# Attention over 32 images: a written-out order for the first six tiles, with GpSimd inverting the first four row sums

### Which function is being tuned?

```
h = group_norm(x, norm_w, norm_b)                    # 8 groups, eps 1e-5
qkv = einsum('bchw,oc->bohw', h, qkv_w) + qkv_b
q, k, v = split(qkv, 3)                              # q, v as (b, n, c), k as (b, c, n), n = 1024
attn = softmax(einsum('bqc,bck->bqk', q, k) * c ** -0.5)
h = einsum('bqk,bkc->bqc', attn, v), back to (b, c, h, w)
out = x + einsum('bchw,oc->bohw', h, proj_w) + proj_b
```

### Which lines change?

The first six tiles leave the loop and are written out one by one in the queues of all engines; the loop begins at slot 6 (FILL). In the written-out part the first piece of t is 256 columns wide, scores 0 to 2 come before the first value piece, the query terms of the first four tiles are made by products of one column, ScalarE sums half of image 0's statistics and all of image 1's, and the projection bias is folded without a row sum on VectorE. GpSimd makes the inverses of the first four row sums by a power and a product; VectorE goes on making the later ones. The values of half image H start at slot 4H + 6 for the first 32 halves and at 4H + 7 for the others; the end of the loop stays where it was. Two more filler products stand early in the start, and four fewer after the folded weights.

The core of the diff, with the preparation ahead of the first scores, the declarations and the parts of the loop that only change their form left out:

```diff
...
+    TERMS = 4
+    FILL = 6
...
+    START = [4 * H + (FILL if H < B else FILL + 1) for H in range(HALVES)]
+    END = START[-1] + 5
+    PARTS, RESULTS, STORES = {}, {}, {}
+    for H in range(HALVES):
+        for k, (c, part) in enumerate([(0, 0), (0, 1), (1, 0), (1, 1)]):
+            PARTS[START[H] + k] = (H, c, part)
+            if part == 1:
+                RESULTS[START[H] + k + 1] = (H, c)
+        if H % 2 == 1 and H < HALVES - 1:
+            STORES[max(START[H] + 4, SLOTS if H == HALVES - 3 else 0)] = H // 2
...
+    def schedule(b):
+        if b == 0:
+            return dict(t={7: [(1, 0, 0), (1, 1, 0)]}, stats={}, group=None, normalise=None, high={})
+        return dict(t={1: [(0, 0, 1)], 2: [(0, 1, 1)], 5: [(1, 0, 0)], 6: [(1, 1, 0)]}, stats={0: 0, 1: 1}, group=1,
+                    normalise=2, high={2: 0, 3: 1})
...
         def _(pool):
...
             inverse_deviation(0)
 
+
+            for g in range(GT):
+                pool.wait_ge(prob_ready, g + 1)
+                G.tensor_tensor(recip[:, g:g + 1], rowsum[:, g:g + 1], mone[:, :], ALU.pow).then_inc(recip_ready, 1)
+                pool.wait_ge(recip_ready, g + 1)
+                G.tensor_scalar(inverse[:, g:g + 1], recip[:, g:g + 1], PSCALE, None, ALU.mult).then_inc(inverse_ready, 1)
+            add_bias(0)
             for b in range(1, B):
                 inverse_deviation(b)
                 for h in range(2):
                     split_low(b, h)
-                if b == 1:
-                    add_bias(0)
...
         def _(act):
...
+            def channel_sum(n, x, scratch):
+                nc.scalar.activation(scratch, x, ACT.Copy, accum_out=xsum[:, n:n + 1]).then_inc(astep, 1)
+                act.wait_ge(astep, 3 * n + 1)
+                nc.scalar.activation(nmean[:, n:n + 1], xsum[:, n:n + 1], ACT.Copy, scale=-1.0 / N).then_inc(astep, 1)
+            def channel_square(n, c, x, scratch):
+                act.wait_ge(astep, 3 * n + 2)
+                nc.scalar.activation(chan[:, 2 * c:2 * c + 1], xsum[:, n:n + 1], ACT.Copy, scale=1.0 / N)
+                nc.scalar.activation(scratch, x, ACT.Square, bias=nmean[:, n:n + 1],
+                                     accum_out=xsquare[:, n:n + 1]).then_inc(astep, 1)
+                act.wait_ge(astep, 3 * n + 3)
+                nc.scalar.activation(chan[:, 2 * c + 1:2 * c + 2], xsquare[:, n:n + 1], ACT.Copy, scale=1.0 / N).then_inc(gstep, 1)
...
+            spare = [prob[:, GT - 2, :], prob[:, GT - 1, :]]
+            act.wait_ge(chan_clear, 1)
+            act.wait_ge(x0_loaded[0], 16)
+            channel_sum(0, ximg[:, 0, 0, :], norm32[:, 0, :])
+            channel_square(0, 0, ximg[:, 0, 0, :], norm32[:, 0, :])
+            act.wait_ge(x_loaded[1], 16)
+            channel_sum(1, ximg[:, 1, 0, :], spare[0])
             split_high0(0)
             act.wait_ge(factor_ready, 1)
             for k in range(CK):
                 nc.scalar.activation(m_hi[:, k, :], m_place(k), ACT.Copy, scale=fcols[:, 0, k:k + 1]).then_inc(mhi_ready, 1)
             split_high0(1)
-            act.wait_ge(piece_done, pieces["first",] + 1)
+            act.wait_ge(w2_done, 1)
+            nc.scalar.activation(w32[:, :, :], w2_place, ACT.Copy).then_inc(w32_ready, 1)
             act.wait_ge(tbias_ready, 1)
             for m in range(CK):
-                last = nc.scalar.activation(t_hi[:, 0, m, 0:P], bank_of("first")[:, m * P:(m + 1) * P], ACT.Identity,
-                                            bias=tbias[:, m:m + 1])
-            last.then_inc(piece_hi, 1)
+                act.wait_ge(piece_done, pieces["first", m] + 1)
+                nc.scalar.activation(t_hi[:, 0, m, 0:FIRST], ps_o[m][:, 0:FIRST], ACT.Identity,
+                                     bias=tbias[:, m:m + 1]).then_inc(piece_hi, 1)
             split_high0(2)
+            channel_square(1, 0, ximg[:, 1, 0, :], spare[0])
+            channel_sum(2, ximg[:, 1, 1, :], spare[1])
+            channel_square(2, 1, ximg[:, 1, 1, :], spare[1])
+            for m in range(CK):
+                t_high(0, m, 0)
+            exponent(0)
             act.wait_ge(factor_ready, 2)
             for k in range(CK):
-                nc.scalar.activation(w2_hi[:, k, 0:C], w2_place[:, k, :], ACT.Copy,
+                nc.scalar.activation(w2_hi[:, k, 0:C], w32[:, k, :], ACT.Copy,
                                      scale=fcols[:, 1, k:k + 1]).then_inc(w2hi_ready, 1)
-
-            for g in range(SLOTS + 1):
+            exponent(1)
+            v_high(0, 0)
+            probability_high(0)
+            exponent(2)
+            v_high(0, 1)
+            probability_high(1)
+            exponent(3)
+            for m in range(CK):
+                t_high(0, m, 1)
+            for k in range(2, GT):
+                probability_high(k)
+                v_high(0, k)
+            v_high(0, GT)
+            exponent(GT)
+            v_high(0, GT + 1)
+            probability_high(GT)
+            exponent(GT + 1)
+            v_high(0, FILL)
+            for h in range(2):
+                split_high(1, h)
...
         def _(dve):
...
+            dve.wait_ge(w32_ready, 1)
+            row_maxima(1, w32[:, :, :])
+            spread_largest(1, raw[:, 3 * CK + 1:])
             maximum(0)
+            dve.wait_ge(terms_done, 1)
+            V.tensor_scalar(dquery[:, 0:TERMS], bank_of("query_terms")[:, 0:TERMS], dconst[:, :], unscale[:, 0:1], ALU.add,
+                            ALU.mult).then_inc(dq_ready, 1)
+            top_logit(0)
+            logit_shift(0)
             scale_from(1)
             step(V.tensor_scalar(unscale[:, 1:2], quarter[:, 1:2], 1.0 / PSCALE, None, ALU.mult))
+            for m in range(CK):
+                t_low(0, m, 0)
+            maximum(1)
+            top_logit(1)
+            logit_shift(1)
             for k in range(CK):
                 dve.wait_ge(w2hi_ready, k + 1)
-                last = V.scalar_tensor_tensor(out=w2_lo[:, k, 0:C], in0=w2_place[:, k, :], scalar=fcols[:, 1, k:k + 1],
+                last = V.scalar_tensor_tensor(out=w2_lo[:, k, 0:C], in0=w32[:, k, :], scalar=fcols[:, 1, k:k + 1],
                                               in1=w2_hi[:, k, 0:C], op0=ALU.mult, op1=ALU.subtract)
             last.then_inc(w2_ready, 1)
             settle()
-
-            for g in range(END):
+            maximum(2)
+            top_logit(2)
+            logit_shift(2)
+            v_low(0, 0)
+            probability_low(0)
+            maximum(3)
+            top_logit(3)
+            logit_shift(3)
+            v_low(0, 1)
+            probability_low(1)
+            for m in range(CK):
+                t_low(0, m, 1)
+            for k in range(2, GT):
+                probability_low(k)
+                v_low(0, k)
+            query_term(0, GT)
+            maximum(GT)
+            top_logit(GT)
+            logit_shift(GT)
+            v_low(0, GT)
+            query_term(0, GT + 1)
+            maximum(GT + 1)
+            top_logit(GT + 1)
+            logit_shift(GT + 1)
+            invert(GT)
+            scale_inverse(GT)
+            v_low(0, GT + 1)
+            group_stats(1)
+            probability_low(GT)
+            normalise(1)
...
         def _(pe):
...
+            pe.wait_ge(w32_ready, 1)
             for m in range(CK):
-                last = t_product(bank_of("first")[:, m * P:(m + 1) * P], 0, m, slice(0, P))
-            last.then_inc(piece_done, 1)
-
-            for g in range(END):
+                to = slice(m * P, (m + 1) * P)
+                for k in range(CK):
+                    T.matmul(ps_x[1][:, P + m:P + m + 1], w32[:, k, to], cols[:, 8 + CK + k:9 + CK + k], start=(k == 0),
+                             stop=False)
+                for k in range(CK):
+                    last = T.matmul(ps_x[1][:, P + m:P + m + 1], wpt[:, k, to], cols[:, 4 + k:5 + k], start=False,
+                                    stop=(k == CK - 1))
+            last.then_inc(bout_done, 1)
+            pe.wait_ge(piece_lo, pieces["first", CK - 1] + 1)
+            half_scores(0, 0)
+            t_piece(0, 0, 0)
+            half_scores(0, 1).then_inc(scores_done, 1)
+            pe.wait_ge(dcol_ready, 1)
+            for k in range(TERMS):
+                at = slice(k * P, (k + 1) * P)
+                last = split_product(bank_of("query_terms")[:, k:k + 1],
+                                     lambda c: n_hi[:, 0, c, at], lambda c: n_lo[:, 0, c, at],
+                                     lambda c: w2_hi[:, c, C:VW], lambda c: w2_lo[:, c, C:VW], CK)
+            last.then_inc(terms_done, 1)
+            t_piece(0, 1, 0)
+            largest_everywhere(1)
+            scores(1)
+            scores(2)
+            for k in range(2):
+                v_piece(0, k)
+            scores(3)
+            for m in range(CK):
+                t_piece(0, m, 1)
+            for k in range(2, GT):
+                v_piece(0, k)
+            for g in range(GT, FILL):
+                scores(g)
```

(200 more changed lines are left out.)

52 lines of the change are left out of this document (30 added, 22 removed).

### What does the profiler show before the change?

The page is one execution under the profiler, slowest core; times in us unless marked ns, Lnnn a source line. Parts: engine busy times, 40 slices in busy tenths (PEclk is TensorE's granted clock), DMA queues, the critical chain, the costliest instruction groups (busy, mean ns, idle before and its releaser), DMA issues.

```text
span 1702.2 us, 23336 instructions
## 1 busy us (share of the span) xinstructions
PE 1686.5 (99%) x8548; PEld 840.8 (49%) x8548; DVE 1294.4 (76%) x2814; ACT 856.1 (50%) x1229; POOL 258.4 (15%) x164
## 2 busy tenths in 40 slices
PE   8899999999999999999999999999999999999999
PEld 4444445544444544544444544454454544444454
DVE  6877777777777787777777777877777777778764
ACT  3555545555455554455554455544555544555542
POOL 0211101111011111011111111110111110111100
PEclk8999999999999999999999999999999999999999
DMA  2656565555665555555566555555655556555555
GB/s 80 116 110 133 126 131 121 121 106 130 128 133 108 108 131 126 129 128 115 105 134 126 135 108 110 126 129 125 135 104 108 137 124 136 106 117 120 105 106 117
DMA packets 559363, 203.94 MB, mean 120 GB/s; under 512 B 541969, under 2 KB 542225, under 8 KB 559250
## 3 DMA queue, kind: packets, MB, share of 16 engines
q1 hardware_dynamic: 559104, 202.45, 56.1%
q10 hardware_dynamic: 146, 0.01, 0.0%
HBM read 34.61 MB, written 33.55 MB: 40 GB/s over the span
## 4 chain that ended last, share of the span: by engine, by line
PE 98%; DVE 1%; ACT 1%; issue 0%; DVEq 0%
PE ps_s L711 38%; PE ps_x L711 19%; PE ps_o L781 13%; PE ps_o L783 13%; PE ps_o L782 13%; PE ps_o L711 0%; DVE negmax L483 0%; ACT prob L365 0%; PE ps_s L804 0%; PE ps_x L697 0%; DVE t_lo L466 0%; PE ps_x L796 0%; PE ps_s L821 0%; ACT t_hi L356 0%; DVE norm L460 0%
## 5 line engine op out<-in xcount | busy, mean ns | idle before, releaser
L373 ACT ACTIVATE p_hi<-prob,inverse 128x1024 f16<-128x1024 f32 x256 | 294.0, 1148 | 401.8 <-DVE inverse L507 401.8
L365 ACT ACTIVATE prob<-ps_s,shift,unscale 128x1024 f32<-128x1024 f32 x256 | 308.2, 1204 | 259.0 <-DVE shift L496 259.0
L711 PE MATMUL ps_s<-n_hi,t_hi 128*128 128x512 f16 x1024 | 389.6, 380 | 5.6 <-DVE t_lo L466 2.5
L483 DVE TENSOR_REDUCE negmax<-ps_s 128x1 f32<-128x1024 f32 x256 | 312.3, 1220 | 108.3 <-PE ps_s L711 108.3
L711 PE MATMUL ps_s<-n_hi,t_lo 128*128 128x512 f16 x1024 | 389.5, 380 | 0.0
L711 PE MATMUL ps_s<-n_lo,t_hi 128*128 128x512 f16 x1024 | 389.4, 380 | 0.0
L781 PE MATMUL ps_o<-pt_hi,v_hi 128*128 128x512 f16 (+1 forms) x1024 | 387.2, 378 | 0.0
L782 PE MATMUL ps_o<-pt_lo,v_hi 128*128 128x512 f16 (+1 forms) x1024 | 387.2, 378 | 0.0
L783 PE MATMUL ps_o<-pt_hi,v_lo 128*128 128x512 f16 (+1 forms) x1024 | 387.2, 378 | 0.0
L512 DVE SCALAR_TENSOR_TENSOR p_lo<-prob,inverse,p_hi 128x1024 f16<-128x1024 f32 x256 | 327.8, 1280 | 1.2 <-ACT p_hi L373 1.2
L311 POOL TENSOR_TENSOR n_lo<-norm,n_hi 128x1024 f16<-128x1024 f32 x62 | 132.0, 2129 | 322.4 <-ACT n_hi L343 322.4
(11 more groups left out here) (112 smaller groups left out, 1717.9 us busy)
## 6 DMA issues: line engine op xcount, KB each, us to landing
ximg<-in_x SPq DMA_DIRECT2D x31, 1024.0 KB, 5.3
out<-ximg SPq DMA_DIRECT2D x31, 1024.0 KB, 4.8
pt_hi<-p_hi SPq DMA_TRANSPOSE x256, 3.0
pt_lo<-p_lo SPq DMA_TRANSPOSE x256, 3.1
ximg<-in_x SPq DMA_DIRECT2D x2, 512.0 KB, 5.5
out<-ximg SPq DMA_DIRECT2D x3, 256.0 KB, 3.6
wqk<-in_qkv_w SPq DMA_DIRECT2D x1, 512.0 KB, 4.3
wv<-in_qkv_w SPq DMA_DIRECT2D x1, 256.0 KB, 6.0
```

The source lines that it names most:

```text
L365: nc.scalar.activation(prob[:, j, :], ps_s[g % 2][:, :], ACT.Exp, bias=shift[:, j:j + 1], scale=unscale[:, 0:1], accum_out=rowsum[:, j:j + ...
L373: nc.scalar.activation(p_hi[:, j, :], prob[:, j, :], ACT.Copy, scale=inverse[:, j:j + 1]).then_inc(phi_ready, 1)
L483: V.tensor_reduce(negmax[:, g % GT:g % GT + 1], ps_s[g % 2][:, :], AX.X, ALU.max, negate=True).then_inc(max_ready, 1)
L711: last = T.matmul(dst, lhs(k), rhs(k), start=(n == 1), stop=(n == 3 * chunks))
```

### What were the times without the change?

| what | value |
|---|---|
| time, median of 3 runs | 1704.17 us (1703.62 to 1704.17) |
| profiled execution, its time and its span | 1703.9 us, 1702.2 us |
| TensorE busy | 1686.5 us, 99% of the span |
| VectorE busy | 1294.4 us, 76% |
| ScalarE busy | 856.1 us, 50% |
| GpSimd busy | 258.4 us, 15% |
| mean granted TensorE clock | 0.996 of full speed |

### What happened to the run time?

New time over old: 0.9939, so faster.

The changed kernel takes 1693.66 us (median of 6 runs, 1692.16 to 1694.64) against 1703.89 us (6 runs): a ratio of 0.9939, 95% interval 0.9926 to 0.9952, so 10.2 us less. The profiled execution took 1693.66 us, with a span of 1691.9 us against 1702.2 us before.

What follows compares the result with a forecast made beforehand. TensorE was taken to set the time from about 70 us on; of 7.8 + 6.8 = 14.6 us lost in the start about 4 stay, a gain near 10.5 us, giving 1694.0 us, between 1688.5 and 1700.0.

Steps and rivals of the forecast that it cites:

- the body is untouched, the gain lies in the start: Whole kernel: from about 70 us TensorE is full and its work almost unchanged; the start gains near 10.5 us.
- the wait of 3.5 us for the weights is covered: Start: scores 1 and 2 ahead of the first value tile cover TensorE's 3.5 us wait for the folded value weights' low half.
- image 1's statistics and normalisation leave VectorE's path between the first tiles: Start, between the first tiles: the new order moves this image 1 work off VectorE's path; no separate size given.
- values that begin a slot earlier give TensorE work sooner: Start: values begin at slot 6 instead of 7, giving TensorE work sooner; no separate size given.
- of 14.6 us of idle and half clock about 4 us stay: Start: 7.8 us idle TensorE plus up to 6.8 us of reduced clock; about 4 stay, a gain near 10.5 us.
- the three stretches that were summed: Between 20 and 60 us: idle TensorE of 4.61 + 0.31 + 2.86 us, reduced clock up to 2.5 + 2.6 + 1.7 us.
- 2 us of new waits around tiles 3 to 5: Start, around tiles 3 to 5: an estimated 2 us of new waits, part of the about 4 us that stay.
- 1.4 us for GpSimd's power and product on each of the first four tiles, hidden: First four tiles: inverses on GpSimd take some 1.4 us a tile, VectorE 0.3; priced at nothing because ScalarE does other work.
- 0.3 us for the one slot without values: Slot 134, the one slot without values: costs perhaps 0.3 us.
- The way to the other side: Values a slot earlier: 0.5 us transpose waits in 32 halves, 16 us against 10.5, 1709.7 us; slower by over 0.2%: 0.04.

### Why was the prediction right in its time, and where its terms were wrong?

The main cause, shown: the new order of the start keeps TensorE at work and at its full clock. Its largest part is that scores 1 and 2 stand ahead of the first value pieces. With the first two value pieces moved ahead of scores 1 (the kernel before had one there) and nothing else but the low half of their weights, the kernel took 1698.93 us instead of 1693.66: a wait of 3.26 us for the low half of the folded value weights, and about 2.7 us lost to half clock after it, in an execution of 1700.36 us. The other parts, each taken back alone, cost 4.4 us (image 1's statistics on VectorE, right ahead of the group statistics), 1.8 us (the first piece of t 1.92 us later) and 1.5 us (all values a slot later). These sum, with the 5.3 us, to 13.0 us, more than the 10.2 us gained. So they don't add up; how they share what they overlap in was not tried. The wider first piece of t, the query terms by products of one column and the new way of the projection bias were not taken back alone, so their shares stay open.

- Forecast: the body is untouched, the gain lies in the start. Right: at equal work TensorE is 10.5 us ahead by 63 us, and the spans differ by 10.3 us. After 80 us no wait of TensorE is recorded in either kernel.
- Forecast: the wait of 3.5 us for the weights is covered, image 1's statistics and normalisation leave VectorE's path between the first tiles, and values that begin a slot earlier give TensorE work sooner. Right: with the value pieces moved ahead, with the statistics back on VectorE, and with all values a slot later the kernel lost 5.3, 4.4 and 1.5 us. The normalisation is still VectorE's, but it now comes after tile 4's p_lo, at 51.91 us. That the statistics caused the 2.15 us wait for t_lo of the kernel before is read from its order of time; in the run they stood at a later place.
- Forecast: of 14.6 us of idle and half clock about 4 us stay. This step failed twice, in opposite directions, and the total came out because the errors cancel. The start before lost more than the three stretches that were summed: from the first piece of t on 10.1 us of waits, where the sum had 7.8, and about 6.0 us to half clock, where it had up to 6.8 (three stretches of 1.5, 2.9 and 1.6 us, read from the distances between the starts of matmuls against those at full clock), 16.1 us. The first piece itself starts at 16.07 us instead of 18.69, another 2.6 us that the sum did not have (one execution each; in the five variants that did not move it, it stood at 15.80 to 16.75 us). In exchange about 8 us stay, not 4: 5.8 us of waits, 1.6 us of half clock and 0.6 us of query terms. So 16.1 + 2.6 - 8.0 = 10.7 us, and 10.5 us were read at equal work. That 1694.0 us came so close to 1693.66 us was luck in these terms.
- Forecast: 2 us of new waits around tiles 3 to 5. The size for those tiles was about right (1.34 us for t_lo ahead of scores 4 and 0.41 us for the transposes ahead of the first values), but 1.64 and 2.15 us more stand in slot 7, where image 1's n_lo and VectorE's v_lo come late. The second of them is mostly p_lo held up by GpSimd: with GpSimd's second subtraction put after it, it fell from 2.15 to 0.72 us, and the kernel took 1692.22 us with the half clock after it gone as well. Of the first, about 1.0 us is argued from the order of time: GpSimd's power for image 1 took 1.70 us instead of 0.69 behind a p_lo of VectorE, and the normalisation began as it ended; no run moved it.
- Forecast: 1.4 us for GpSimd's power and product on each of the first four tiles, hidden. They took 0.88 us with the gap between them, and the hiding is shown: with the inverses back on VectorE the kernel took 1693.92 us, the same.
- Forecast: 0.3 us for the one slot without values. No wait is recorded there; the term is nil.
- The way to the other side, transposes that come 0.5 us late in each of 32 halves when values start a slot earlier: only the first half image shows it, with 0.41 us, and with all values a slot later the kernel was slower by 1.5 us, not faster.

### What carries over to other kernels?

Where one engine is full through the body, price the start as that engine's calendar: when its first useful instruction can begin, which waits follow, and what clock it is granted after them; all three were parts of this gain. If a wait for prepared data can't be shortened, put work that needs other data ahead of it: two tiles of scores covered 3.5 us here. An operation taken off a busy engine is worth nothing where that engine was in time for its reader; look at the reader's start first.

### What did the runs show of the hardware?

A VectorE instruction with two inputs in SBUF was held while GpSimd ran a subtraction. In the changed kernel, GpSimd and then VectorE, in order of time:

```profile
50.18 1.70 POOL L327 TENSOR_TENSOR rstd<-var,mhalf 128x2 f32<-128x2 f32 x1 [5.98 <-DVE var L531]
54.61 4.22 POOL L332 TENSOR_TENSOR n_lo<-norm,n_hi 128x1024 f16<-128x1024 f32 x2 [2.74 <-ACT n_hi L372]
```

```profile
50.01 1.28 DVE L591 SCALAR_TENSOR_TENSOR p_lo<-prob,inverse,p_hi 128x1024 f16<-128x1024 f32 x1
51.91 1.53 DVE L537 TENSOR_SCALAR norm<-ximg,wide_t,rstd 128x1024 f32<-128x1024 f32 x2 [0.62 <-POOL rstd L327]
...
54.14 1.21 DVE L560 TENSOR_REDUCE negmax<-ps_s 128x1 f32<-128x1024 f32 x1
...
55.70 1.05 DVE L573 TENSOR_TENSOR shift<-ntop,dquery 128x1 f32<-128x1 f32 x1
56.68 3.23 DVE L591 SCALAR_TENSOR_TENSOR p_lo<-prob,inverse,p_hi 128x1024 f16<-128x1024 f32 x1
```

The two subtractions take 2.12 to 2.13 us each. The maximum of 54.14 us, whose one input is in PSUM, ran beside the first in its usual 1.21 us. VectorE's p_lo starts at 56.68 us, as the second subtraction does, and ends at 59.91: the subtraction's end at 58.83 us and p_lo's usual 1.28 us give 60.1. Both begin at about 56.7 us, so which was first can't be read. The shift ahead of it (usually 0.16 us) took 1.05 us and ended as the first subtraction did. The other way round, GpSimd's power (usually 0.69 us) took 1.70 us when it started at 50.18 us behind a p_lo that ran to 51.29 us. The Trainium skill, "SBUF — State Buffer", sections "Who interferes with whom" and "Summary: rules for kernel authors", says that a VectorE instruction with two SBUF inputs contends with a GpSimd instruction that reads SBUF, and that the later one is blocked until the first is done. The trace agrees in both directions, and the run that moved the subtraction behind p_lo brought it back to 1.27 us.

Half clock does not follow the same wait each time. The changed kernel's profiled execution ran from 60.5 to 63.9 us with 0.43 us between matmuls of 512 columns after a wait of 2.15 us; with the inverses on VectorE the same wait of 2.15 us was followed by the full clock:

```profile
60.00:70.00 10.00, 9.24 (x45) 4.27 (x46) 7.58 (x18) 5.13 (x7) 1.75 (x2) 1.00 0.43 82
```

Of the changed kernel's six runs the two with a mean granted clock of 1.000 took 1692.16 and 1692.67 us, and the four with 0.998 or 0.999 took 1693.66 to 1694.64 us: this goes with most of its spread. Between matmuls of 512 columns there were 0.43 us at half and 0.22 us at full clock. The Trainium skill, "TensorE: Matmul & The Clock Gate", Part 1, gives the two levels as 1.2 and 2.4 GHz, and the trace agrees with that ratio.
